# The causal mask moved from TensorE to VectorE for half of the heads, and cut into array quarters for the rest

### What is the reference?

```python
q1, q2 = (q[..., :DH], q[..., DH:])          # DH = 32, T = 256, H = 16
mask = jnp.triu(jnp.full((T, T), -jnp.inf, dtype=x.dtype), k=1)[None, None]
s1 = jnp.einsum('bhtd,bhsd->bhts', q1, k1) * scale + mask
s2 = jnp.einsum('bhtd,bhsd->bhts', q2, k2) * scale + mask
a1 = jax.nn.softmax(s1, axis=-1)
a2 = jax.nn.softmax(s2, axis=-1)
diff = a1 - lam * a2
out = jnp.einsum('bhts,bhsd->bhtd', diff, v)
```

### Which lines change?

Row minima of the halves whose scores are written in slots 2 to 5 are taken by a `tensor_tensor_reduce` for each of four (map, query tile) pairs: it reads the scores from PSUM, adds a mask from SBUF, writes the sum back to PSUM in place and gives the row minimum. TensorE writes no mask for these; the first score matmul starts the bank. For all other halves TensorE adds the mask with 64x64 pieces, two for each map: queries 0 to 63 of each diagonal block (256 columns) and queries 64 to 127 against keys 64 to 127 (128 columns), on array quarters, with the two heads' pieces in different row halves. The triangle constant repeats every 64 rows for that, a second mask of 256 columns joins the table, and a no-op stands ahead of the scores on TensorE and ahead of the new VectorE instructions.

```diff
--- before.py
+++ after.py
@@ -34,6 +34,7 @@
 EPS = 1e-5
 SCALE = 1.0 / math.sqrt(DH)
 MASKED = 1e30
+MASKED_LATE = (2, 3, 4, 5)
 STEPS = [0, 0, 10, 4, 9]
 HALFWAY = [0, 0, 2, 3, 9]
 SLOTS = 8
@@ -43,7 +44,7 @@
 SLOT_BYTES = WPAIR * 4
 
 
-IDENT, TRI, HEADS, COS, SIN, KEY0, SPARE, SPCOL, TAB = 0, 128, 384, 512, 640, 768, 770, 834, 836
+IDENT, TRI, HEADS, COS, SIN, KEY0, SPARE, SPCOL, MASK, TAB = 0, 128, 384, 512, 640, 768, 770, 834, 836, 1092
 
 GW, GB, QB, KB, VB, LAM, COLS = 0, 8, 16, 18, 20, 22, 150
 
@@ -680,6 +681,15 @@
             def lowest(j, h):
 
                 dve.wait_ge(head_full[h], (r * UNITS + (j + 1)) * 2)
+                if (j if h else j - 1) in MASKED_LATE:
+                    alone(dve)
+                    for t in range(TT):
+                        s = slice(t * P, P + 2 * t * P)
+                        for q in (2 * h, 2 * h + 1):
+                            ins = vec.tensor_tensor_reduce(psum[:, q, s], psum[:, q, s], tab[:, MASK + P - t * P:MASK + 2 * P], 1.0, MASKED,
+                                                           ALU.add, ALU.min, low[:, j % 2, 4 * t + q:4 * t + q + 1])
+                    ins.then_inc(head_low[h], 1)
+                    return
                 for t in range(TT):
                     at = 4 * t + 2 * h
                     ins = vec.tensor_reduce(low[:, j % 2, at:at + 2], psum[:, 2 * h:2 * h + 2, t * P:P + 2 * t * P],
@@ -960,14 +970,18 @@
             def scores(pairs):
 
                 maps = [(j, q) for j, h in pairs for q in (2 * h, 2 * h + 1)]
-                for _, q in maps:
-                    diagonal = psum[:, q, 0:4 * P].rearrange("p (a b) -> p a b", a=2)[:, :, 0:P]
-                    nc.tensor.matmul(diagonal, ident_b[:, :], tri_b[:, :, :], start=True, stop=False, skip_group_check=True)
+                late = (pairs[0][0] if pairs[0][1] else pairs[0][0] - 1) in MASKED_LATE
+                for q in (q for n in range(2) for _, q in maps[n::2] if not late):
+                    mine = slice(q // 2 * HD, q // 2 * HD + HD)
+                    for to in range(2):
+                        above = psum[to * HD:to * HD + HD, q, 0:4 * P].rearrange("p (a b) -> p a b", a=2)[:, :, to * HD:P]
+                        nc.tensor.matmul(above, ident_b[mine, mine], tri_b[mine, :, 0:P - to * HD], start=True, stop=False,
+                                         skip_group_check=True)
                 for t in range(TT):
                     for j, q in maps:
                         rows, s = slice(DH * q, DH * q + DH), slice(t * P, P + 2 * t * P)
                         ins = nc.tensor.matmul(psum[:, q, s], qT[rows, j, t * P:(t + 1) * P], kT[rows, j // 4, 0:(t + 1) * P],
-                                               start=False, stop=(t == 1), skip_group_check=True)
+                                               start=(late and t == 0), stop=(t == 1), skip_group_check=True)
                         if t == 1:
                             ins.then_inc(head_full[q // 2], 1)
 
@@ -1029,6 +1043,7 @@
             def visit(s):
                 if s2:
                     pe.wait_ge(head_done[0], r * UNITS + (s + 1))
+                    alone(pe)
                     scores([(s, 1), (s + 1, 0)] if s + 1 < UNITS else [(s, 1)])
 
             def collect(j):
@@ -1521,8 +1537,9 @@
 
     tabs = np.zeros((P, TAB), np.float32)
     tabs[:, IDENT:IDENT + P] = np.eye(P)
-    tri = np.where(np.arange(P)[None, :] > np.arange(P)[:, None], MASKED, 0.0)
+    tri = np.where(np.arange(P)[None, :] > np.arange(P)[:, None] % HD, MASKED, 0.0)
     tabs[:, TRI:TRI + 2 * P] = np.tile(tri, (1, 2))
+    tabs[:, MASK + P:MASK + 2 * P] = np.where(np.arange(P)[None, :] > np.arange(P)[:, None], MASKED, 0.0)
     tabs[:, HEADS:HEADS + P] = np.kron(np.eye(P // HD), np.full((HD, HD), 1.0 / HD))
     inv = (1.0 / np.float32(10000.0) ** (np.arange(0, DH, 2, dtype=np.float32) / np.float32(DH))).astype(np.float32)
     angle = (np.arange(T, dtype=np.float32)[:, None] * inv[None, :]).astype(np.float32).astype(np.float64)
```

### What did one profiled run look like?

The page is one execution under the profiler, slowest core; times in us unless marked ns, Lnnn a source line. Parts: engine busy times, 40 slices in busy tenths (PEclk is TensorE's granted clock), DMA queues, the critical chain, the costliest instruction groups (busy, mean ns, idle before and its releaser), DMA issues. The chain is left out here.

```text
span 1850.8 us, 29775 instructions
## 1 busy us (share of the span) xinstructions
PE 1712.2 (93%) x8898; PEld 906.8 (49%) x8898; DVE 1320.5 (71%) x3721; ACT 829.8 (45%) x2962; POOL 705.5 (38%) x903
## 2 busy tenths in 40 slices
PE   5799999999999999999999999999999879489996
PEld 2454645454555555555555555555555444223331
DVE  3576787878778778787878787878777764465553
ACT  0454545454545454545454545454545542122221
POOL 2344444444444444444444444434343330123332
PEclk9899999999999999999999999999999999699998
DMA  5000001000100010001000010100000416499994
GB/s 201 24 1 12 35 25 35 24 34 24 34 24 34 24 34 24 34 24 34 24 28 30 23 35 23 35 23 24 15 32 12 190 44 241 133 331 381 373 376 89
DMA packets 45219, 145.46 MB, mean 79 GB/s; under 512 B 3632, under 2 KB 3888, under 8 KB 44912
## 3 DMA queue, kind: packets, MB, share of 16 engines
q1 hardware_dynamic: 38000, 127.02, 18.0%
q0 software_dynamic: 7168, 17.83, 4.1%
HBM read 118.08 MB, written 26.76 MB: 78 GB/s over the span
## 5 line engine op out<-in xcount | busy, mean ns | idle before, releaser
L419 POOL TENSOR_SCALAR ex<-ex,rden 128x128 f32<-128x128 f32 (+1 forms) x512 | 403.7, 804 | 535.5 <-DVE cmul L694 535.5
L477 ACT ACTIVATE ex<-psum,low 128x128 f32<-128x128 f32 (+1 forms) x1024 | 417.0, 422 | 406.2 <-DVE low L685 405.9
L939 PE MATMUL psum<-wqkv_sb,xnT 128*128 128x512 f32 x768 | 357.4, 610 | 6.7 <-DVE rope L676 5.8
L685 DVE TENSOR_REDUCE low<-psum 128x2 f32<-128x256 f32 (+1 forms) x512 | 259.7, 549 | 58.9 <-PE psum L969 58.9
L939 PE MATMUL psum<-wo_sb,oT 128*128 128x512 f32 x512 | 226.7, 597 | 3.6 <-DVE oT L830 3.4
L939 PEld LDWEIGHTS psum<-wqkv_sb,xnT 128*128 128x128 f32 x768 | 140.9, 193 | 162.1 <-issue 162.1
L703 DVE SCALAR_TENSOR_TENSOR diff<-ex,cmul 128x128 f32<-128x128 f32 (+1 forms) x512 | 189.4, 432 | 42.7 <-POOL ex L419 42.6
L477 ACT ACTIVATION_READ_ACCUMULATOR ex<-psum,low 128x1 f32 x1024 | 211.5, 207 | 0.0
L398 POOL TENSOR_SCALAR ve<-mv 128x1 f32<-128x1 f32 x96 | 21.9, 229 | 377.9 <-DVE mv L650 377.8
L485 ACT COPY diffT<-psum 128x384 f32<-128x384 f32 x256 | 111.2, 494 | 91.5 <-PE psum L949 91.1
L939 PEld LDWEIGHTS psum<-wo_sb,oT 128*128 128x128 f32 x512 | 95.5, 191 | 113.2 <-issue 108.9
(11 more groups left out here) (170 smaller groups left out, 2437.8 us busy)
## 6 DMA issues: line engine op xcount, KB each, us to landing
w_slot<-wexp SPq DMA_DIRECT2D x32, 1536.0 KB, 15.2
w_slot<-wexp SPq DMA_DIRECT2D x32, 768.0 KB, 17.2
table<-row SPq DMA_DIRECT2D x16, 576.0 KB, 2.9
xt<-x SPq DMA_DIRECT2D x16, 512.0 KB, 3.3
ct<-ctx SPq DMA_DIRECT2D x16, 512.0 KB, 3.3
x<-x SPq DMA_DIRECT2D x16, 512.0 KB, 3.3
out<-x SPq DMA_DIRECT2D x16, 512.0 KB, 2.7
wqkv_sb<-wqkv SPq DMA_DIRECT2D x3, 1024.0 KB, 8.7
```

Of the source, the lines that this page charges most:

```text
L419: ins = nc.gpsimd.tensor_scalar(ex[:, j % 2, 2 * h, s], ex[:, j % 2, 2 * h, s], rden[:, j % 2, k:k + 1], None, ALU.mult)
L477: ins = nc.scalar.activation(ex[:, j % 2, q, s], psum[:, q, s], ACT.Exp, bias=low[:, j % 2, k:k + 1], scale=-1.0, accum_out=den[:, j % 2, ...
L685: ins = vec.tensor_reduce(low[:, j % 2, at:at + 2], psum[:, 2 * h:2 * h + 2, t * P:P + 2 * t * P], AX.X, ALU.min)
L939: return nc.tensor.matmul(out_, lhsT, rhs, start=start, stop=stop)
```

### How long did it take before?

| | before |
|---|---|
| median of three runs | 1851.73 us |
| the profiled execution | 1852.62 us |
| its span | 1850.8 us |
| TensorE busy | 1712.2 us (93%) |
| VectorE busy | 1320.5 us (71%) |
| ScalarE busy | 829.8 us (45%) |
| GpSimd busy | 705.5 us (38%) |
| bf16 mask matmuls (L965) | 512 instructions, 80.7 us busy |
| row minima (L685) | 512 instructions, 259.7 us busy |
| mean granted TensorE clock | 0.973 |

### What was predicted before the run?

The prediction took TensorE to bound the rounds: 34 us from dropped masks plus 8 from quarter masks, less 3 for the no-op and 13 for waits in slot 3, saves 26 us, giving 1826 us, between 1805 and 1868.

### What happened to the run time?

About level: a run takes 0.32% less time than it did.

The changed kernel takes 1846.35 us (median of 13 runs, 1844.0 to 1848.63) against 1852.48 us before (13 runs). The ratio is 0.9968, 95% interval 0.9959 to 0.9976: 6 us faster, where 26 were forecast.

The account below looks back on a forecast made before the run.

Parts of the forecast that it names:

- TensorE bounds the rounds, so its work is worth its time: All rounds: TensorE works without a gap in middle slots and VectorE waits for it, if other engines keep up.
- Masks cost a visit 0.53 us; four visits in 16 rounds give 34 us: TensorE, four visits a round losing their masks whole: 0.53 us saved each, 34 us over 16 rounds.
- Quarter masks bring 8 us, less 3 for the no-op: TensorE's other visits: eight quarter pieces at 0.4 us replace four full masks, 8 us gained; no-op takes back perhaps 3 us.
- Four of the new minima take 1.4 us: VectorE, masked halves: four new instructions take 1.4 us, 0.45 us more per half and 0.9 us more per slot.
- Slot 3 is the tight one and costs 0.8 us a round; slots 2, 4 and 5 set no pace: Slot 3: 0.63 us slack, TensorE waits 0.8 us, 13 us over 16 rounds; VectorE sets no pace in 2, 4, 5.
- The strongest way to the slow side: Slots 2 to 5: four new minima take 2.1 us, VectorE overruns, ending at 1885 us; chance of slower by over 0.2%: 0.24.

### Why was the prediction wrong?

The forecast was 1826 us, 26 us less than before; measured were 6 us less. The main cause is a wait for code, for which the forecast had no term; it took 7.8 of the 20 us that are missing. About 6 more went in the last round of attention, where TensorE's granted clock was lower, and 6 because the masks were worth less than forecast. The change lengthened VectorE's loop body from 330 to 386 recorded instructions, and after each of 11 jumps back VectorE then stood for 2.8 to 3.1 us instead of 0.3 us, with five packets of the instruction queue in each of these rounds. About 0.7 us of each reached TensorE, 7.8 us in all: with VectorE's program written out without its loop, and nothing else changed, the changed kernel took 1837.7 us instead of 1846.35, while the kernel before, written out likewise, stayed at 1853.2 us. That length and place of the body are the reason, and not the new instruction, was shown by the traces of two more kernels: the kernel before with 56 waits on a semaphore already up in its loop, and so 386 instructions in it, got the same 3 us, and a kernel with the new instruction in two slots had them too and lost them when 70 instructions ahead of its loop moved it down.

The Trainium skill, page "Runtime: NRT & Kernel Launch", section "Instruction fetch mechanics", says that a taken branch to code outside the window at hand must first fetch it, while straight code is fetched ahead. The traces agree on that (3 us after the jump, no such wait in written-out code). The same section of the Trainium skill puts the window at two blocks of 256 instructions for engines such as VectorE. Here code came in packets of 128 instructions, and no grid of blocks of 256 fits: with blocks that begin at 64, 320, 576 and so on, two would hold the loop from instruction 598 to 984 (the kernel before with the 56 waits), and with blocks that begin at 448 and 704 two would hold the changed kernel's, from 566 to 952, and both were fetched anew in each pass. On this the measurement decides.

Step by step:

- **TensorE bounds the rounds, so its work is worth its time.** This held, slots 2 and 3 apart, in the rounds in which projections fill its waits. It failed in the last one, and this is the second cause. There TensorE waits in every slot, and with four visits' masks gone, and its waits longer, it was granted 1.2 GHz for 23.9 us instead of 10.2; the round took 89.5 us instead of 84.5. Forty matmuls without use, put into its waits, brought the clock from 0.87 back to 0.94 and the round to 84.2 us, and the whole kernel from 1846.35 to 1841.81 us. The rounds are of one execution each, and this round took up to 86.0 us in other kernels that do the same in it as the kernel before, so the 4.9 us are less certain than the 4.5 us between the medians of whole runs. The forecast had counted a gain of 1.6 us in this round.
- **Masks cost a visit 0.53 us; four visits in 16 rounds give 34 us.** Mis-sized: the stretch between visits fell by 0.44 us, which is 1.76 us a round and 28 us over 16. The time between the starts of masks and scores is 0.53 us, but the scores without masks start 0.52 us after the last product's matmul starts, where masks start 0.43 us after it. The same 0.52 us stand ahead of the quarter masks, so these 0.09 us fall on every such visit. Whether they are the new no-op or come with the smaller pieces of the array, no run separates.
- **Quarter masks bring 8 us, less 3 for the no-op.** Right in sum: 0.29 us a round, just under 5 us over 16 rounds. Its parts were not: from the masks to the scores the eight pieces took 0.34 us and not 0.4, and the 0.09 us of the last step took more back than the 3 us put down for the no-op. With masks on quarters in all slots and none on VectorE the kernel took 1842.4 us, so this part alone does as well as the whole change.
- **Four of the new minima take 1.4 us.** Too much: 1.23 us, so 0.29 us more per half instead of 0.45.
- **Slot 3 is the tight one and costs 0.8 us a round; slots 2, 4 and 5 set no pace.** Wrong place. Without the wait for code slot 3 costs 0.19 us and slot 2 costs 0.44 us. In slot 2 TensorE's second projection needs a bank that VectorE frees with its copy of the unit before last, which stands behind both halves' minima and the difference. Before the change that copy ended at 810.18 and the projection began at 810.92: 0.74 us of slack. The forecast had looked at the exponentials and at the difference, not at the banks. In sum 0.63 us against 0.8: that the total came out near is luck, as the larger part came in a slot and by a wait that the forecast did not have. The slack in slot 3 was also read too large: 823.13 is where ScalarE's next copy starts, while the accumulator read of the last exponential ends at 823.26, so 0.50 us were left rather than 0.63.
- **The strongest way to the slow side**, a new minimum of 2.1 us that makes VectorE overrun everywhere, did not come: four take 1.23 us, and VectorE's busy time rose by 30 us only. The sum there was also off: 80 us against 42 gained makes 1890 us, not 1885.

The account: 14 rounds give 18.9 us as the written-out kernel has them (1.10 us in the first, 1.37 us in each other), and 0.7 us come at the start and in the experts; the code takes back 7.8 us and the last round 4.9 us in these two executions. That leaves 6.9 us, against 6.6 us between the two spans.

### What carries over to other kernels?

Where a loop runs on an engine, its code is a resource like a buffer: before adding instructions to the body, count them and look at the idle time after the jump back (marked "issue") and at the packets of the instruction queue inside the rounds; a body may also be moved by a few instructions instead of being cut. When work is taken from TensorE, look apart at the stretches where it is not the limit, and read the granted clock there, in more than one execution: less work can mean a slower clock. And for each engine that gets later, follow every thing it releases, the banks that its copies free as well as the values it makes.

### What did the runs show of the hardware that was not expected?

- Loop bodies of VectorE that touch three pieces of 128 instructions brought no packets of the instruction queue in their passes and 0.3 us after the jump back; bodies that touch four brought five packets in each pass and 2.8 to 3.1 us before the next instruction. A body of 358 instructions did either, by where it began (510 or 580). Written-out code showed no such wait, with 56 packets of the queue instead of 84.
- Forty bf16 matmuls of 128x256 in TensorE's idle time made the changed kernel 4.5 us faster (1846.35 to 1841.81 us), and 3.2 us faster with VectorE's program written out (1837.7 to 1834.46 us).
- A `tensor_tensor_reduce` with PSUM on both sides runs as two instructions. Its own takes 0.30 us for 128 elements and 0.47 us for 256, and the reading of the accumulator (0.14 us) overlaps with the next one: the starts are 0.22 to 0.24 and 0.38 us apart.
